# Experts block: router matmul turned round, normalised rows made by ScalarE; scan block: one more scan buffer and a changed order of side work

**Trace summary.** How to read it: one execution, slowest core, us unless ns; L and a number is a source line. 1 busy time by engine, 2 the same in 40 slices (tenths; PEclk the granted TensorE clock), 3 DMA queues, 4 the chain that set the end, 5 groups by cost and what they waited for, 6 DMA issues and landing times. The chain is left out here.

```text
span 4154.3 us, 44270 instructions
## 1 busy us (share of the span) xinstructions
PE 3545.6 (85%) x14682; PEld 2297.6 (55%) x14682; DVE 2714.6 (65%) x4086; ACT 1901.7 (46%) x2906; POOL 2291.7 (55%) x1270
## 2 busy tenths in 40 slices
PE   6999999881999977888988888888888867279998
PEld 3555555570666643555555555555555556256665
DVE  5555555378531116889899999998998995854111
ACT  3333333220221216777777777777777752012121
POOL 1111111000654515999999999999999990045553
PEclk8999999955999988889998999998999976589999
DMA  1010110160344440000000000000000005224443
GB/s 65 31 31 30 37 38 20 31 199 3 84 128 101 122 132 19 6 16 16 11 6 16 16 16 16 16 16 16 16 16 11 3 9 155 66 54 126 105 121 69
DMA packets 199866, 206.65 MB, mean 50 GB/s; under 512 B 40064, under 2 KB 186368, under 8 KB 199696
## 3 DMA queue, kind: packets, MB, share of 16 engines
q1 hardware_dynamic: 171024, 169.87, 13.1%
q0 software_dynamic: 28672, 34.63, 4.9%
HBM read 153.01 MB, written 51.45 MB: 49 GB/s over the span
## 5 line engine op out<-in xcount | busy, mean ns | idle before, releaser
L1447 POOL TENSOR_TENSOR b_hc<-b_du,b_b_all 128x1024 f32<-128x1024 f32 x512 | 1198.1, 2364 | 117.3 <-PE b_ps_y L1760 103.4
L1592 ACT ACTIVATE b_ps_a<-b_delta,b_a_log 128x512 f32<-128x512 f32 x1024 | 687.9, 690 | 255.6 <-DVE b_hc L1866 251.3
L1760 PEld LDWEIGHTS b_ps_y<-b_ident,b_hc 128*128 128x128 f32 x4096 | 547.2, 157 | 198.5 <-issue 89.2
L1866 DVE TENSOR_TENSOR_SCAN b_hc<-b_ps_a,b_carry,b_hc 128x512 f32<-128x512 f32 x512 | 625.2, 1269 | 45.9 <-ACT b_ps_a L1592 26.5
L1760 PE MATMUL b_ps_y<-b_ident,b_hc 128*128 128x128 f32 x4096 | 616.9, 301 | 32.8 <-POOL b_hc L1457 32.8
L1866 DVE TENSOR_TENSOR_SCAN b_hc<-b_ps_a,b_hc 128x512 f32<-128x512 f32 x512 | 608.0, 1216 | 50.0 <-ACT b_ps_a L1592 28.7
L1881 DVE TENSOR_TENSOR b_hc<-b_hc,b_ps_c 128x1024 f32<-128x1024 f32 x352 | 423.1, 1202 | 52.6 <-PE b_ps_c L1767 51.8
L231 POOL TENSOR_TENSOR a_sq<-a_hs 128x1024 f32<-128x1024 f32 x16 | 30.9, 1934 | 674.2 <-DVE a_hs L506 674.2
L1457 POOL TENSOR_TENSOR b_hc<-b_hc,b_c_some 128x1024 f32<-128x1024 f32 x160 | 378.3, 2364 | 7.1 <-DVE b_carry L1872 3.7
L370 PE MATMUL a_ring<-a_h,a_w_mlp 128*128 128x512 f32 x768 | 344.4, 597 | 5.7 <-DVE a_h L477 5.7
L1666 PE MATMUL b_side<-b_xin,b_diag_conv 128*128 128x512 f32 x512 | 243.6, 599 | 4.5 <-ACT b_xin L1489 2.1
(11 more groups left out here) (381 smaller groups left out, 5788.5 us busy)
## 6 DMA issues: line engine op xcount, KB each, us to landing
f_w<-in_f_w SPq DMA_DIRECT2D x32, 1024.0 KB, 7.2
g_w<-in_f_w SPq DMA_DIRECT2D x32, 1024.0 KB, 7.2
b_xr<-x SPq DMA_DIRECT2D x17, 512.0 KB, 4.4
a_xt<-in_x SPq DMA_DIRECT2D x16, 512.0 KB, 3.9
a_xr<-in_x SPq DMA_DIRECT2D x16, 512.0 KB, 4.6
x<-a_yt SPq DMA_DIRECT2D x16, 512.0 KB, 3.2
f_xt<-x SPq DMA_DIRECT2D x16, 512.0 KB, 4.5
rows_tab<-f_xn SPq DMA_DIRECT2D x16, 512.0 KB, 3.2
```

The lines of the kernel that those rows point to most:

```text
L1447: eng.tensor_tensor(hc[:, u % RING], du[:, Hu % 2, 2 * i:2 * i + 2], b_all[:, n].unsqueeze(1).broadcast_to([P, 2, CH]), ALU.mult).then_inc ...
L1592: eng.activation(ps_a[:, q % BANKS], delta[:, H % 2, 2 * i + j], ACT.Exp, scale=a_log[:, 2 * i + j, n:n + 1]).then_inc(a_ready, 1)
L1760: mm = eng.matmul(ps_y[:, t, j * P:j * P + P], hc[:, m % RING, j, t * P:t * P + P], ident[:, :], start=False, stop=m % NS == NS - 1, is_tr ...
L1866: eng.tensor_tensor_scan(h, ps_a[:, (2 * m + j) % BANKS], h, first, ALU.mult, ALU.add).then_inc(scanned, 1)
```

**Starting point.**

- time, median of 3: 4158.99 us (4149.49 to 4159.36)
- profiled execution: 4156.07 us, span 4154.3 us
- busy over the span: PE 85%, PEld 55%, DVE 65%, ACT 46%, POOL 55%
- first router, about 826 to 929 us: granted TensorE clock 0.50
- scan block, about 1600 to 3425 us: POOL busy 93% of 1700 to 3300 us
- experts' first product (L918), 512 columns, at clock 1.00 in 1080 to 1520 us: 512 matmul records for 256 products, 224.2 us busy
- rows normalised by ScalarE in the scan block (L1581), 128x256: 28.9 us for 56
- x chunk of 512 KB to landing: 4.5 us

**Task.**

```python
def _L0_ffn_ref(x, norm_weight, router_weight, router_bias, fc1_weight, ...):
    ...
    rms = jnp.sqrt(jnp.mean(xf * xf, axis=-1, keepdims=True) + EPS)
    xn = xf / rms * norm_weight
    logits = xn @ router_weight.T + router_bias
    probs = jax.nn.softmax(logits, axis=-1)
    _, idx = jax.lax.top_k(logits.T, top_k)
    xe = xn[idx]
    ...  # fc1, gelu, fc2 of each expert, weighted by its gate, scattered back
def _L0_attn_b_ref(x, W_in, conv_w, conv_b, W_x, W_dt, b_dt, A_log, D, W_out):
    x_in, res = jnp.split(x @ W_in, 2, axis=-1)
    x_conv = silu(_causal_dw_conv(x_in, conv_w, conv_b))
    dt, Bm, Cm = jnp.split(x_conv @ W_x, [DT_RANK, DT_RANK + N_STATE], axis=-1)
    delta = jax.nn.softplus(dt @ W_dt + b_dt)
    y = _selective_scan(x_conv, delta, -jnp.exp(A_log), Bm, Cm, D)
    return y * silu(res) @ W_out
x = x + _L0_attn_a_ref(_layernorm(x), ...)
x = x + _L0_ffn_ref(_layernorm(x), ...)
x = x + _L0_attn_b_ref(_layernorm(x), ...)
x = x + _L0_ffn_ref(_layernorm(x), ...)
```

**Modification.** In the experts block the router weights become the stationary side, in a 240-column tile of zeros around them, of which a window of 128 columns is taken so that the logits of chunk pair n land in partitions 16n to 16n+15; 512 tokens move per matmul, and all chunks of one parity accumulate in one PSUM bank. The result is by_e directly; the bias is added with it, and the transposes go the other way, for the softmax, behind it. ScalarE makes the normalised rows by scale and shift in place of VectorE. The tokens have four load buffers in place of two and are loaded ahead of the weights; the bias is loaded in eight pieces. The router's loops are written out. The constants of the search are made in step 4 of the router in place of after it. In the scan block the ring has seven buffers in place of six, two gate projections move to other steps, and the two silu passes change places.

```diff
@@ -556,9 +557,10 @@
         var2 = sb("var2", [P, 2, TB])
         std2 = sb("std2", [P, 2, TB])
         inv2 = sb("inv2", [P, 2, TB])
-        hscale = sb("hscale", [P, TB])
-        w_router = sb("w_router", [P, KD, E])
-        b_router = sb("b_router", [P, E])
+        hscale = sb("hscale", [P, 2, TB])
+        hshift = sb("hshift", [P, 2, TB])
+        w_router = sb("w_router", [P, KD, 2 * P - E])
+        b_router = sb("b_router", [P, 1])
         normw = sb("normw", [P, KD])
         logits = sb("logits", [P, NT, E])
         probs = sb("probs", [P, NT, E])
...
@@ -671,12 +676,7 @@
 
         def router_steps(eng, step):
 
-            for k in range(-1, 4):
-                step(Place(k // 2, k % 2), k)
-            with eng.Fori(2, NCH // 2 - 1) as i:
-                step(Place(i, 0), None)
-                step(Place(i, 1), None)
-            for k in range(NCH - 2, NCH + 2):
+            for k in range(-1, NCH + 2):
                 step(Place(k // 2, k % 2), k)
 
         def in_router(k, ahead):
...
@@ -689,23 +689,19 @@
 
         @block.sync
         def _(eng):
-            eng.dma_start(w_router[:, :, :], w["f_router"].rearrange("(k p) e -> p k e", p=P)).then_inc(weights_in, 16)
-            eng.dma_start(b_router[:, :], w["f_router_b"].partition_broadcast(P)).then_inc(weights_in, 16)
+            for c in range(XB):
+                eng.dma_start(xt[:, c], x_chunks[c]).then_inc(x_loaded[c], 16)
+            eng.wait_ge(router_zero, 1)
+            eng.dma_start(w_router[:, :, P - E:P], w["f_router"].rearrange("(k p) e -> p k e", p=P)).then_inc(weights_in, 16)
             eng.dma_start(normw[:, :], w["f_norm"]).then_inc(weights_in, 16)
-            for c in range(2):
-                eng.dma_start(xt[:, c], x_chunks[c]).then_inc(x_loaded[c], 16)
-
-            def router(c, more):
-                eng.wait_ge(rows_ready, c.n + 1)
-                eng.dma_start(rows_chunks[c.n], xn[:, c.parity]).then_inc(rows_stored[c.parity], 16)
-                if more:
-                    eng.dma_start(xt[:, c.parity], x_chunks[c.shift(2).n]).then_inc(x_loaded[c.parity], 16)
-
-            with eng.Fori(0, NCH // 2 - 1) as i:
-                router(Place(i, 0), True)
-                router(Place(i, 1), True)
-            router(Place(NCH // 2 - 1, 0), False)
-            router(Place(NCH // 2 - 1, 1), False)
+            for j in range(NJ):
+                eng.dma_start(b_router[j * E:j * E + E, :], w["f_router_b"].rearrange("(e o) -> e o", o=1)).then_inc(weights_in, 16)
+
+            for c in range(NCH):
+                eng.wait_ge(rows_ready, c + 1)
+                eng.dma_start(rows_chunks[c], xn[:, c % 2]).then_inc(rows_stored[c % 2], 16)
+                if c + XB < NCH:
+                    eng.dma_start(xt[:, c % XB], x_chunks[c + XB]).then_inc(x_loaded[c % XB], 16)
 
             def list_round(g):
 
...
@@ -739,6 +735,7 @@
 
         @block.gpsimd
         def _(eng):
+            eng.memset(w_router[:, :, :], 0.0).then_inc(router_zero, 1)
             eng.memset(ident[:, :], 0.0).then_inc(ident0, 1)
             eng.wait_ge(ident0, 1)
             eng.affine_select(out=ident[:, :], in_=ident[:, :], compare_op=ALU.not_equal, fill=1.0,
...
@@ -813,13 +810,28 @@
                     eng.wait_ge(tr_done, KD * c.n + q + 1)
                     eng.activation(xcols[:, c.parity, q], ps_tr[:, q], ACT.Copy, scale=normw[:, q:q + 1]).then_inc(tr_read, 1)
 
+            def rows_stage(c):
+                eng.wait_ge(scale_ready, c.n + 1)
+                if c.n >= 2:
+                    eng.wait_ge(rows_stored[c.parity], 16 * c.pair)
+                    eng.wait_ge(tr_done, KD * (c.n - 1))
+                for t in range(TB):
+                    ins = eng.activation(xn[:, c.parity, t], xt[:, c.n % XB, t], ACT.Identity,
+                                         bias=hshift[:, c.parity, t:t + 1], scale=hscale[:, c.parity, t:t + 1])
+                ins.then_inc(rows_ready, 1)
+
             def router(at, k):
+                if in_router(k, 0):
+                    rows_stage(at)
                 if in_router(k, -1):
                     turned_stage(at.shift(-1))
                 if in_router(k, 1):
                     std_stage(at.shift(1))
 
             router_steps(eng, router)
+            eng.wait_ge(logits_turned, 1)
+            eng.activation(logits[:, :, :].rearrange("p t e -> p (t e)"), ps_y[:, :, :].rearrange("p a b -> p (a b)"),
+                           ACT.Copy).then_inc(logits_copied, 1)
             eng.wait_ge(exp_in, 1)
             eng.activation(probs[:, :, :], probs[:, :, :], ACT.Exp).then_inc(exp_done, 1)
 
...
@@ -858,12 +870,13 @@
                     mm.then_inc(tr_done, 1)
 
             def route(c):
+
                 eng.wait_ge(tr_read, KD * c.n + KD)
-                c.wait(eng, logits_read, c.n - 1)
-                for t in range(TB):
-                    for kb in range(KD):
-                        mm = eng.matmul(ps_y[:, c.parity, t * E:t * E + E], xcols[:, c.parity, kb, t * P:t * P + P],
-                                        w_router[:, kb], start=kb == 0, stop=kb == KD - 1)
+                at_e = P - E - E * c.pair
+                for kb in range(KD):
+                    mm = eng.matmul(ring[:, c.parity], w_router[:, kb, at_e:at_e + P], xcols[:, c.parity, kb],
+                                    start=c.pair == 0 and kb == 0, stop=c.pair == NJ - 1 and kb == KD - 1,
+                                    skip_group_check=True)
                 mm.then_inc(logits_done, 1)
 
             def router(at, k):
...
@@ -875,10 +888,10 @@
             router_steps(eng, router)
 
 
-            eng.wait_ge(logits_read, NCH)
+            eng.wait_ge(by_e_ready, 1)
             for q in range(NQ):
-                mm = eng.transpose(ring[:, q // 4, (q % 4) * P:(q % 4) * P + P], logits[:, q * NJ:q * NJ + NJ].rearrange("p j e -> p (j e)"), ident[:, :])
-            mm.then_inc(by_e_done, 1)
+                mm = eng.transpose(ps_y[:, q // 4, (q % 4) * P:(q % 4) * P + P], by_e[:, q * P:q * P + P], ident[:, :])
+            mm.then_inc(logits_turned, 1)
 
             for n in range(1 + 31 + 1):
                 eng.wait_ge(counts_in, n + 1)
...
@@ -963,11 +976,10 @@
 
             def stats_stage(c):
 
-                eng.wait_ge(x_loaded[c.parity], 16 * c.pair + 16)
+                eng.wait_ge(x_loaded[c.n % XB], 16 * (c.n // XB) + 16)
                 for t in range(TB):
-                    ins = eng.bn_stats(stats[:, t], xt[:, c.parity, t])
+                    ins = eng.bn_stats(stats[:, t], xt[:, c.n % XB, t])
                 ins.then_inc(stats_steps, 1)
-                c.wait(eng, rows_ready, c.n)
                 wait_alone(eng, stats_steps, c.n + 1, passed)
                 for t in range(TB):
                     ins = eng.bn_aggr(mv[:, t], stats[:, t])
...
@@ -977,76 +989,67 @@
                 link_router(c, 4, eng.tensor_tensor(inv2[:, 1], inv2[:, 0], mv[:, :, 1], ALU.mult))
                 eng.tensor_scalar(var2[:, 1], inv2[:, 1], FFN_EPS, None, ALU.add).then_inc(stats_ready, 1)
 
-            def rows_stage(c):
+            def scale_stage(c):
                 eng.wait_ge(std_ready, c.n + 1)
+                if c.n >= 2:
+                    eng.wait_ge(rows_ready, c.n - 1)
                 link_router(c, 5, eng.reciprocal(inv2[:, :, :], std2[:, :, :]))
-                link_router(c, 6, eng.tensor_tensor(hscale[:, :], inv2[:, 0], inv2[:, 1], ALU.mult))
-                if not (c.fixed and c.n < 2):
-
-                    eng.wait_ge(rows_stored[c.parity], 16 * c.pair)
-                    eng.wait_ge(tr_done, KD * (c.n - 1))
-                for t in range(TB):
-                    ins = eng.tensor_scalar(xn[:, c.parity, t], xt[:, c.parity, t], mv[:, t, 0:1], hscale[:, t:t + 1],
-                                            ALU.subtract, ALU.mult)
-                ins.then_inc(rows_ready, 1)
-
-            def logits_stage(c):
-                eng.wait_ge(logits_done, c.n + 1)
-
-                eng.tensor_tensor(logits[:, :, :].rearrange("p (q j) e -> p q j e", j=NJ)[:, TB * c.parity:TB * c.parity + TB, c.pair],
-                                  ps_y[:, c.parity, 0:TB * E].rearrange("p (t e) -> p t e", e=E),
-                                  b_router[:, :].unsqueeze(1).broadcast_to([P, TB, E]), ALU.add).then_inc(logits_read, 1)
+                link_router(c, 6, eng.tensor_tensor(hscale[:, c.parity], inv2[:, 0], inv2[:, 1], ALU.mult))
+                eng.scalar_tensor_tensor(hshift[:, c.parity], mv[:, :, 0], -1.0, hscale[:, c.parity],
+                                         ALU.mult, ALU.mult).then_inc(scale_ready, 1)
+
+            def digits_and_masks():
+                eng.wait_ge(consts, NCONST)
+
+                eng.tensor_copy(iota_lo[:, :], iota_i[:, :])
...
+                link(eng.scalar_tensor_tensor(before[:, :], before[:, :], row_j[:, 0:1], same_e[:, :], ALU.is_gt, ALU.mult))
 
             def router(at, k):
```

(74 more changed lines are left out.)

**After the run.** The edit saved 1.1% of the run time.

The changed kernel takes 4107.46 us (median of 4 executions, 4105.06 to 4113.99) against 4154.24 us of the kernel before on the same chip: a ratio of 0.9891, 95% interval 0.9869 to 0.9913, or 47 us less, clear of noise. The profiled execution has a span of 4104.7 us against 4154.3 us, with a mean granted clock of 0.913 against 0.891.

The account below looks back on a forecast made before the run. GpSimd was taken to pace the scan block, and TensorE at clock 0.50 to fill the router. The terms 60 + 15 + 8 - 4 gave 79 us less: 4080 us, range 4035 to 4130 us.

Parts of the forecast that it names:

- both of its parts: Scan block, 60 us less from one more ring buffer; routers, 15 + 8 - 4 us less.
- The router's pace: Router chunks: 0.5 us less in each of 32 chunks, 15 us, with the clock up part of the time.
- The router's end: Last two products shrink and 2.0 us of transposes leave the path: 4 us in each of two routers, 8 us.
- The router's start: Weights arrive behind four chunks and in ten pieces: a cost of about 2 us twice, 4 us.
- The seventh buffer: Scan block ring: one step more of slack cuts GpSimd's waits for TensorE by about 4 us a chunk, 60 us.
- The moved gate projection: Scan block: TensorE's moved gate work named as a wait that could replace the ring's; no size of its own.
- The way to lose that the prediction described: Clock stays 0.50, router's start costs 5 us twice, another scan-block wait replaces the ring's: near 4172 us; slower given 0.02.

**Why the time fell inside the range though both of its parts were off.**

**The main cause of the 47 us is the turned router product, through TensorE's clock.** The two routers gave 39 us (19.2 and 19.9 us in the traces). With the old product put back in the changed kernel, and all else new, it took 4168.2 us in one execution, 61 us more than the changed 4107.5 us. In the old form the router ran at a granted clock of 0.50 (1.2 GHz) from end to end, with TensorE's records filling 36.35 of 38 us; in the new form the clock was 0.78 over the first 30 us and 1.00 (2.4 GHz) from then on. The product by itself got no cheaper: in a chunk that the lower clock met, the four new records took 3.51 us, against 3.44 us for the old sixteen. At 1.00 they took 1.88 us, and the transposes 1.04 to 1.14 us instead of 1.97 us. The Trainium skill, "TensorE: Matmul & The Clock Gate", section "What's actually happening", says that the default state is throttled and that activity releases the throttle. The trace agrees for the new product, but the old one was 96% busy by its records and never left 0.50. What in the new records brings the clock up (their columns, their number, or the fewer weight loads) no run here separates.

**The router's pace was under-sized.** The prediction had the clock up for part of the time and took 0.5 us off a chunk, 15 us in all. Measured, a chunk went from 81.5 / 15 = 5.43 us to 61.9 / 15 = 4.13 us, about 39 us over both routers. The reasoning was right that ScalarE would be next: its rows pass takes 2.07 us and its copies 1.24 us of a 3.98 us chunk. Rows by ScalarE are a part of the gain: with VectorE making them a chunk took 4.93 us and the kernel 22 us more, in one execution.

**The router's end was right in kind and small in size.** It was reckoned at 4 us each; from the last rows to the search's first pass the time fell from 12.9 to 7.3 us in both, 5.6 us each.

**The router's start was under-sized.** Weights behind the tokens, and in ten pieces, were put at 2 us each. Measured, the first rows came 6.0 us later in the first router and 4.9 us later in the second. The eight small loads of the bias took 4.0 us to issue, and VectorE, which waits for all the weights before its first statistics, was released by the last of them at 836.4 us, where it had begun at 831.6 us. Most of this is the weights' place behind four chunks of tokens: with the old product put back the bias was loaded in one piece, in the same place, and the first rows came only 1.8 and 1.1 us sooner.

**The seventh buffer is the step that failed.** The prediction took GpSimd to be the pace of the scan block, since 103 us of its idle time were waits for TensorE's release, and turned one step of slack into 4 us a chunk, 60 us. The buffer alone, with the new routers, took 4109.6 us (4097.0 to 4115.2 us), and its block was 12.5 us shorter (1810.0 to 1797.5 us). Its wait for TensorE did fall, to 35.3 us, but GpSimd took up new ones: 45.2 us for VectorE's scans ahead of its own products, up from 3.7 us, and 10.3 us for ScalarE ahead of the softplus pass. All its waits inside the block together fell only from 109.6 to 100.0 us. A wait that ends last on one engine was taken for a cost that one more buffer removes, while the engine has other waits behind it in its own order. That VectorE has to catch up the same lost time, since it is busy 1445 of 1600 us itself, is in keeping with this but was only argued; making GpSimd's products one step later to loosen the tie cost 94 us, so that point stays open.

**Two edits that the sum left out decide the rest of the scan block.** The prediction gave the swapped silu passes no term. Alone, with six buffers, they made the block 16.7 us shorter. The gate's silu runs first, and VectorE's idle time just ahead of its gated product, 28.8 us in the kernel before, was 9.8 us; the trace names no releaser for it, but the product had started right at the end of that silu (2478.31 us behind 2478.21 us). With the ring alone it stayed at 28.7 us. The moved gate projection the prediction did name, as a way to lose. With seven buffers and the swap, putting the gates back made the kernel 15 us faster (4092.1 us, ratio to the kernel before 0.9848, 0.9831 to 0.9864, where the change has 0.9891, 0.9869 to 0.9913). The last projection, moved to step 24 of 32, takes 3.78 us at a clock of 0.50 and holds ScalarE 2.45 us ahead of its decays, so that VectorE stands for 3.87 us once a chunk. It stayed so when the silu passes were left out. With six buffers the trace has pauses as long, 3.9 us at most, and the move cost only 1 us of the block; why it costs more with seven is not shown.

**The sum, and luck.** Reckoned 15 + 8 - 4 = 19 us for the routers and 60 us for the scan block, 79 us; measured 39 and 12 us, less 2 us or so elsewhere, in the traces, and 47 us by the medians. The two errors, of opposite sign, cancelled in part. They were not what kept the time, 4107 us, inside 4035 to 4130 us: 19 us of the routers as reckoned and 12 us of the scan block as measured would have made some 4123 us. The range reached down to 24 us less than before, of 79 us forecast, and its width holds the time; that the time came as near as it did is luck, since the reasoning on the scan block was off by 48 us. The way to lose that the prediction described had two things right, 5 us for each router's start and other waits in the ring's place; it had the clock wrong.

**What to carry to other kernels.**

Where TensorE looks full at a granted clock of 0.50 with many weight loads and few moving columns, try the product turned, so that the many columns move: here that brought the clock from 0.50 to 1.00, which was the product's whole gain within a chunk, since at the lower clock its two forms took the same time. Before counting on one more buffer, follow its engine's own order past the wait that the buffer ends, and see which wait comes next. Look also at the order of passes on an engine that works in order: the one whose reader waits soonest goes first. And put side work into a loop's steps by what it takes at the clock that this stretch really has, and by who waits for it in order.

**What the runs showed of the hardware that had not been expected.**

- A TensorE whose records filled 96% of 38 us (sixteen 16-column products and eight transposes a chunk) stayed at 0.50 for the whole router; with four 512-column records in place of the sixteen it ran at 1.00 from 872 us on, though it was busy only 70% of the time.
- In the scan block the clock falls once a chunk, in each of the eleven chunks looked at. In the chunk shown above it was 1.00 from 2464 to 2470 us, a stretch in which TensorE was busy 3.71 of 6 us, and 0.50 from 2470 to 2480 us, with TensorE busy all the time. Eight transposes then took 1.91 us in place of 1.04 us. TensorE's idle time just before the fall was 2.09 us, for a copy by ScalarE; one of 3.64 us that ended at 2454.7 us was followed by no fall.
- Eight DMAs that load 16 values each took 4.0 us to issue, more than the 2.13 us of four 512 KB loads.
